# Graph network with a state-space scan: a tile's second gathered chunk is weighed before the scan instead of after it

## What was changed

VectorE weighs a tile's second chunk straight after the first, ahead of both halves of the scan. ScalarE takes the second chunk's exponentials before the decays, and copies the turned rows for the projection right after the softplus, before it issues the spread of B and C. TensorE sums the second chunk's slots ahead of the states, and puts the projection of the tile after next between the sums of the first and second half. No instruction is added or left out.

```diff
-            def sum_states(t):
-                for k in range(2):
-                    pe.wait_ge(sems["states"], t * 2 + k + 1)
-                    for n in range(NS):
-                        ins = pe.matmul(ps_y[:, k, :], kp["ident"][:], hs[:, k, n, :], start=n == 0, stop=n == NS - 1)
-                    ins.then_inc(sems["sums"], 1)
+            def sum_states(t, k):
+                pe.wait_ge(sems["states"], t * 2 + k + 1)
+                for n in range(NS):
+                    ins = pe.matmul(ps_y[:, k, :], kp["ident"][:], hs[:, k, n, :], start=n == 0, stop=n == NS - 1)
+                ins.then_inc(sems["sums"], 1)
@@ TensorE, a tile
                 sum_slots(w, 0, FIRST_BUF)
-                sum_states(t)
+                sum_slots(w, 0, SECOND)
+                sum_states(t, 0)
                 if ahead:
                     project(t + 2)
-                sum_slots(w, 0, SECOND)
+                sum_states(t, 1)
                 flow_out(t)
                 stay(pe, w, sum_slots)
@@ ScalarE, a tile
+                exp(w, 0, SECOND)
                 decay(t)
                 if has_front:
                     soft(t + 1)
-                exp(w, 0, SECOND)
+                if ahead:
+                    turn(t + 2)
                 if has_front:
                     spread_bc(t + 1)
                 if ahead:
-                    turn(t + 2)
                     gates(t + 2)
                 store(t)
                 stay(act, w, exp)
@@ VectorE, a tile
                 logits(g, w, 0, FIRST_BUF)
                 weigh(g, w, 0, FIRST_BUF, before)
 
+                logits(g, w, 0, SECOND)
+                weigh(g, w, 0, SECOND)
+                assert g.n == G_PRO + 2 * G_PER - 1, g.n
                 st = new_steps(v, sems["steps"])
                 scan(st, t, 0)
                 outflow(st, t, 0)
                 scan(st, t, 1)
                 outflow(st, t, 1)
 
-                logits(g, w, 0, SECOND)
-                weigh(g, w, 0, SECOND)
-                assert g.n == G_PRO + 2 * G_PER - 1, g.n
                 if front:
                     front_soft_out(st, t + 1)
                 if ahead:
```

## What the kernel has to compute

```
# attention: per edge, softmax over the edges of a target node
proj = (x @ gat_w.T).reshape(n, 4, 64)
e = leaky_relu(s_src[src] + s_tgt[tgt], 0.2)
agg = segment_sum(proj[src] * (exp(e - max) / denom[tgt]), tgt)

# Mamba: 256 channels, 16 states, over the nodes in order
xc, z = split(xs @ in_proj_w.T);  xc = silu(conv4(xc))
dbc = xc @ x_proj_w.T
dt = softplus(dbc[:, :16] @ dt_proj_w.T + dt_proj_b)
h = exp(dt * A) * h + (dt * xc) * B          # step by step
y = (h @ C + xc * D) * silu(z)
out = y @ out_proj_w.T
```

## Baseline

| | us |
|---|---|
| three runs | 7289.87, 7293.04, 7295.65 |
| median | 7293.04 |
| the profiled execution | 7293.3 |
| its span in the trace | 7291.5 |

### One profiled run, no edit

One profiled execution on the slowest core, in us unless ns is written; L12 is line 12 of the kernel. 1 busy time (PEld: TensorE's weight loads), 2 busy tenths in 40 slices (PEclk: granted clock), 3 DMA queues, 4 the chain that ended last, 5 costly groups with the idle time before them and its releaser, 6 DMA issues. The chain is left out here.

```text
span 7291.5 us, 76703 instructions
## 1 busy us (share of the span) xinstructions
PE 3842.9 (53%) x18736; PEld 3087.0 (42%) x18737; DVE 4945.3 (68%) x9261; ACT 1498.9 (21%) x3223; POOL 4571.6 (63%) x4182
## 2 busy tenths in 40 slices
PE   3355445544444666777511212229955656666656
PEld 3133333333334666666401111117844555555534
DVE  7678778888883333344488888866546777777756
ACT  3212111111111011111100000004523333333312
POOL 0510367776665777777577777753557888888611
PEclk8777777777767888888755555559978887777777
DMA  2323456656542333232233333323323433343210
GB/s 91 77 75 110 140 152 179 165 158 172 158 132 78 86 88 85 83 89 82 60 86 95 95 86 101 94 75 143 115 77 97 120 112 110 110 118 110 80 37 14
DMA packets 488358, 753.18 MB, mean 103 GB/s; under 512 B 266095, under 2 KB 341433, under 8 KB 481324
## 3 DMA queue, kind: packets, MB, share of 16 engines
q0 software_dynamic: 221280, 560.96, 27.9%
q10 hardware_dynamic: 72136, 118.30, 4.5%
q1 hardware_dynamic: 194816, 72.51, 4.1%
HBM read 744.81 MB, written 87.48 MB: 114 GB/s over the span
## 5 line engine op out<-in xcount | busy, mean ns | idle before, releaser
L2390 POOL DMA_INDIRECT m_rows<-scratch_gat,m_index x928 | 1238.6, 1335 | 327.2 <-issue 280.4
L1928 POOL DMA_INDIRECT rel_rows<-scratch_x,rel_index x928 | 1013.6, 1092 | 296.5 <-issue 281.8
L1021 POOL DMA_INDIRECT conv_rows<-scratch_kv,conv_index x928 | 929.9, 1002 | 403.5 <-issue 257.3
L1021 POOL DMA_INDIRECT gat_rows<-scratch_gat,gat_index x928 | 928.8, 1001 | 291.9 <-issue 268.7
L1297 PE MATMUL conv_ps<-conv_work,k_ident 128*128 128x264 f32 x1856 | 660.5, 531 | 748.3 <-DVE conv_work L1097 657.4
L1297 PEld LDWEIGHTS conv_ps<-conv_work,k_ident 128*128 128x128 f32 x1856 | 493.8, 273 | 914.7 <-issue 786.8
L2193 PE MATMUL rel_ps<-rel_factor,rel_rows 128*128 128x128 f32 x3712 | 599.4, 337 | 276.1 <-DMA rel_rows<-scratch_x,rel_index 275.8
L2193 PEld LDWEIGHTS rel_ps<-rel_factor,rel_rows 128*128 128x128 f32 x3712 | 581.4, 250 | 288.8 <-DMA rel_rows<-scratch_x,rel_index 172.8
L2448 PE MATMUL m_ps<-m_work,k_ident 128*128 128x256 f32 x1664 | 492.5, 463 | 230.2 <-DVE m_work L2676 229.6
L2448 PEld LDWEIGHTS m_ps<-m_work,k_ident 128*128 128x128 f32 x1664 | 389.0, 239 | 321.7 <-issue 251.5
L724 PE MATMUL gat_ps<-k_ident,gat_cur 128*128 128x128 f32 x50 | 17.2, 447 | 927.1 <-DVE gat_cur L1149 927.1
(11 more groups left out here) (534 smaller groups left out, 8768.8 us busy)
## 6 DMA issues: line engine op xcount, KB each, us to landing
m_bc<-scratch_bc ACTq DMA_DIRECT2D x25, 2048.0 KB
scratch_pairs<-c_logs ACTq DMA_DIRECT2D x25, 1600.0 KB, 6.8
d_pairs<-scratch_pairs SPq DMA_DIRECT2D x25, 1600.0 KB
conv_rows<-scratch_kv,conv_index POOLq DMA_INDIRECT x928
rel_rows<-scratch_x,rel_index POOLq DMA_INDIRECT x928
gat_rows<-scratch_gat,gat_index POOLq DMA_INDIRECT x928
m_rows<-scratch_gat,m_index POOLq DMA_INDIRECT x928, 2.7
scratch_runs<-e_runs_sb ACTq DMA_DIRECT2D x1, 6453.1 KB
```

Source lines behind the costliest of these rows:

```text
L1021: pool.indirect_dma_start(out=rows[b][:, s, :], out_offset=None, in_=table, in_offset=bass.IndirectOffsetOnAxis(ap=index[b][:, s:s + 1], a ...
L1928: pool.indirect_dma_start(out=rows[b][:, g, :], out_offset=None, in_=dr["x1"], in_offset=bass.IndirectOffsetOnAxis(ap=index[b][:, g:g + 1] ...
L2390: pool.indirect_dma_start(out=rows[b][:, s, :], out_offset=None, in_=dr["gat3"], in_offset=bass.IndirectOffsetOnAxis(ap=index[b][:, s:s + ...
```

## A guess before measuring

The prediction took GpSimd's gathers to bound the scan stage, with the body cancelling within a few us; the last two tiles add 9.6 us, less 1 to 3 us of projection waits, so 7 us more: 7300 us, range 7286 to 7314.

## On the chip

About level: a run takes 0.49% more time than it did.

| | before | changed |
|---|---|---|
| median, us | 7292.94 | 7327.06 |
| lowest to highest | 7289.09 to 7295.65 | 7325.08 to 7332.6 |
| span of the profiled execution | 7291.5 | 7321.9 |

These are medians of eight launches of each kernel, side by side. The change made the kernel slower by 34.1 us; the ratio is 1.0049, with a 95% interval of 1.0038 to 1.006. That is outside the forecast range (7286 to 7314). In the two traces the difference is 30.4 us.

A forecast was written before the change was run, and what follows sets the result against it.

The forecast's parts named there:

- In the body, gain and cost cancel within a few us: Scan stage before its end: VectorE's lost 14.6 us of projection waits offset possible new waits for second-chunk rows within a few us.
- up to 5 us a time: Scan stage: extra on top if a second-chunk wait makes VectorE late where GpSimd needs a reused buffer, up to 5 us each.
- a sum of its row waits over the whole stage, 91.5 us: Scan stage: VectorE's waits for rows, 91.5 us, taken as part of the slack for waiting on second-chunk rows before the scan.
- VectorE loses its 14.6 us of waits for the projection: Scan stage: VectorE does the same work but no longer waits 14.6 us for the projection.
- GpSimd bounds the body, and the change shortens no gather: Scan stage: GpSimd's gathers, busy 1216.6 us, set the time; none gets shorter, so at most 36.9 us of release waits return.
- The last two tiles grow by 9.6 us: Stage end: second-chunk weighing no longer lies under TensorE's state sum; last tile grows 5.4 us, last but one 4.2 us.
- The 1 to 3 us set against it for projection waits: Last tiles: projection waits that disappear, 1 to 3 us, subtracted from the 9.6 us of growth.
- The forecast of 7 us more: Whole kernel: 9.6 us more in the last two tiles less 1 to 3 us of projection waits, giving 7300 us.
- The way to the faster side: Earlier projection and release remove about half of GpSimd's 36.9 us release waits, nothing lost at the end: about 7275 us; faster 0.12.

## Review

### Why the prediction was wrong

The main cause of the 34.1 us: the second chunk's weighing was taken from a place where it hid waits to one where VectorE has to wait for it, ahead of the scan. It waits there for TensorE's sum of the first chunk, and in the first tiles for the second chunk's rows; and in the last two tiles it no longer covers TensorE's sum of the states. The time came back when that was undone, in three parts: 17.3 us when VectorE took the first chunk's sum between the two halves of the scan and no longer waited for it ahead of the scan, 12.3 us with the first three tiles in the old order, 11.6 us with the last two in the old order, and 36.0 us with all three.

Below, the lag is how much later the changed kernel starts a tile than the kernel before, in their two traces. It is 15.4 us at tile 4, 10.6 at tile 14, 20.7 at tile 23, and 30.0 at the end of the stage.

- **In the body, gain and cost cancel within a few us: the step that failed.** By tile 23 the body had cost 20.7 us. The step rested on one sum over the whole stage, in which GpSimd was nearly always busy. The stage has parts with different limits. In tiles 1 and 2, with six chunks, GpSimd needs the same buffer (buffer 0) twice in a tile, and stood waiting for VectorE already (4.2 and 2.9 us); a wait put ahead of the scan there goes straight to the gathers. The prediction named that case, "up to 5 us a time" on top, but gave it no number in the sum; it came to 5.2 + 6.3 us. In tiles 14 to 22, with four chunks, VectorE sets the pace: before, it waits for no rows after tile 13, which a sum of its row waits over the whole stage, 91.5 us, does not show.
- **A wait was left out altogether: TensorE's sum of the first chunk.** The second chunk's weighing copies that sum out of PSUM. Before, a whole scan lay between the two; right behind the first chunk the copy waits 2.1 to 2.3 us a tile in tiles 14 to 22, 19.9 us in all. This was the largest term: 17.3 us came back without it. It was readable ahead of time: in the trace of before, the second chunk's weighing comes to the copy 4.2 us after its first instruction, while TensorE's sum of a first chunk took 6.57 us in one tile.
- **VectorE loses its 14.6 us of waits for the projection.** Right, they are gone. Six of them, 8.6 us, lay in tiles 14 to 22, where they count. With the wait for the first chunk's sum removed too, these nine tiles took 501.7 us against 511.1 before. In the changed kernel the 19.9 us of the new wait less these 8.6 leave 11.3, and the lag grew by 10.1 us.
- **GpSimd bounds the body, and the change shortens no gather.** The first half holds for tiles 4 to 13, which have mostly five chunks: GpSimd waits for no buffer there, and VectorE's waits of 2.6 to 4.0 us a tile for second chunks do not raise the lag. The second half does not hold: the same 416 gathers were busy 540.4 us in place of 547.2, which is enough for the 4.8 us by which the lag falls there. That the body lost no more is owed in part to this, which the prediction had put at nothing; why they were shorter stays open. Nor is the early weighing shown to be free in the middle: with all three parts undone the kernel took 7291.03 us, as before, but lost 7.0 us in tiles 3 to 13 and gained 9.6 in tiles 14 to 22.
- **The last two tiles grow by 9.6 us.** Right, by the mechanism given: 97.7 us against 88.4, 9.3 us more, by the states' sum that lost its cover; the old order in these two tiles gave back 9.5 us in the trace and 11.6 in the medians. The 1 to 3 us set against it for projection waits did not come, since those tiles have no projection to wait for.
- **The forecast of 7 us more** had the sign right and the size wrong by 27 us. The sign came from the last two tiles alone. The way to the faster side, with half of the 36.9 us of GpSimd's waits for a buffer gone, went the other way: they rose to 76.0 us. The range should have held the case that the prediction itself named, as a tail of 10 to 20 us on the slow side.

### What to carry to other kernels

Split a stage by what its parts wait for before costing a reorder: a stage-wide sum of waits said "GpSimd-bound" where nine of 25 tiles were bound by VectorE. When work moves, list every semaphore it waits on at its new place, also those that never showed a wait at the old one, and time the producer from its own row. Ask what the moved work was hiding: in the tiles that lack the usual fill-in work, at the end of a loop, the cover is gone. And when a kernel with everything undone takes the time of before, compare it with before part by part: here a loss of 7.0 us and a gain of 9.6 us hid in the same median. That the early weighing with the late copy in tiles 14 to 22 alone would be some 9 us faster than before is an estimate from the 9.4 and 9.6 us gained there; no run tried it.

### What the runs showed of the hardware

TensorE's sum of a chunk takes almost twice as long at the head of a tile as behind other work. In a four-chunk tile after the change, from its timeline (its 32 matmuls are the first and the second chunk's sums, 16 each) and VectorE's copy, and then busy time, clock (0.57) and DMA of that stretch:

```profile
6523.64 0.71 PE L2425 MATMUL m_ps<-m_dbc,m_wdt 16*128 16x128 f32 x4 [2.85 <-ACT m_dbc L2510]
6526.15 10.14 PE L2447 MATMUL m_ps<-m_work,k_ident 128*128 128x256 f32 x32 [1.80 <-DVE m_work L2677]
```

```profile
6532.87 0.42 DVE L2691 COPY m_acc<-m_ps 128x256 f32<-128x256 f32 x1 [2.30 <-PE m_ps L2447]
```

```profile
6525.00:6533.00 8.00, 6.85 (x18) 5.57 (x19) 5.22 (x18) 5.20 (x19) 6.17 (x7) 0.57 0.40 96
```

The first chunk's 16 matmuls take from 6526.15 to about 6532.8, 6.6 us, at a granted clock of 0.57 of full speed, mostly the lower of its two levels (1.2 of 2.4 GHz), after TensorE had done 0.71 us of work in the 5.4 us before. In the kernel before, 16 such matmuls late in a tile, right behind the sum of the states and the projection, took 3.62 us at a granted clock of 1.00, and 16 at the head of a tile took 6.57 us, only that nothing waited for them there:

```profile
6052.65 3.62 PE L2448 MATMUL m_ps<-m_work,k_ident 128*128 128x256 f32 x16
...
6089.71 6.57 PE L2448 MATMUL m_ps<-m_work,k_ident 128*128 128x256 f32 x16 [1.84 <-DVE m_work L2676]
```

The Trainium skill, "TensorE: Matmul & The Clock Gate" (Part 1: The HAM clock gate), says that an idle array is clocked at half rate and a busy one at the full rate; this trace agrees. At 3.62 us the sum would have been done at about 6529.8, before VectorE got to the copy, at 6530.57 us (6532.87 less the wait of 2.30). By this estimate the largest loss would not have been there with TensorE at the higher clock; no run here tried that.

The scan stretches a gather that runs beside it. GpSimd's timeline after, 6533 to 6550 us:

```profile
6533.93 1.00 POOL L2390 DMA_INDIRECT m_rows<-scratch_gat,m_index  x1 [0.30 <-issue]
...
6537.74 4.65 POOL L2390 DMA_INDIRECT m_rows<-scratch_gat,m_index  x1 [0.30 <-issue]
6542.69 2.29 POOL L2390 DMA_INDIRECT m_rows<-scratch_gat,m_index  x1 [0.30 <-issue]
```

A gather takes 1.00 us alone, 4.65 beside the 4.42 us scan (from 6537.15 us) and 2.29 beside a 2.29 us product of the scan's stage (from 6541.82 us). The Trainium skill, "SBUF — State Buffer" (Who interferes with whom), says that a VectorE instruction with two inputs in SBUF contends with GpSimd instructions that read SBUF. The trace agrees: the scan and these products have both inputs in SBUF, while the weighing's product, as long (2.29 us) but with its second input in PSUM, left all 265 gathers that ran beside it alone at 0.99 to 1.01 us. When GpSimd waits for a buffer during a scan, that stretching costs it nothing: in tile 0 its wait went from 18.5 to 26.2 us, but the 32 gathers ahead of it were busy 37.5 us in place of 44.7, and the gather behind it starts within 1 us of where it did (before, then after):

```profile
5419.48 1.00 POOL L2390 DMA_INDIRECT m_rows<-scratch_gat,m_index  x1 [18.50 <-DVE m_work L2676]
```

```profile
5418.84 1.00 POOL L2390 DMA_INDIRECT m_rows<-scratch_gat,m_index  x1 [26.18 <-DVE m_work L2677]
```

Over the stage its busy time fell by 18.3 us (1238.6 to 1220.3), so that 39 us more of release waits moved the stage by less.
